# A graph attention layer: loads for two pairs of edge groups, wider node ranges, and the one-hot matrices on the other engines

## The chip, the cores and the metric

The kernel runs on one core of a Trainium2 chip. The metric is the device time of one execution in microseconds, lower is better; the median of several executions is given.

## The reference, cut to what matters

```python
# x (12500, 128), src and dst (200000), dst sorted, edge_attr (200000, 128); H = 8 heads of D = 16
q = (x @ Wq + bq).reshape(N, H, D)
k = (x @ Wk + bk).reshape(N, H, D)
v = (x @ Wv + bv).reshape(N, H, D)
e = (edge_attr @ We).reshape(-1, H, D)
k_e, v_e = k[src] + e, v[src] + e
alpha = jnp.einsum('ehd,ehd->eh', q[dst], k_e) / jnp.sqrt(D)
m = jax.ops.segment_max(alpha, dst, num_segments=N)
a = jnp.exp(alpha - m[dst])
z = jax.ops.segment_sum(a, dst, num_segments=N)
out = jax.ops.segment_sum((a / z[dst])[:, :, None] * v_e, dst, num_segments=N).reshape(N, H * D)
x_r = x @ Wskip + bskip
beta = jax.nn.sigmoid(jnp.concatenate([out, x_r, out - x_r], -1) @ Wbeta)
out = beta * x_r + (1 - beta) * out
y = x + jax.nn.relu(layernorm(out) * ln_gamma + ln_beta)
return layernorm(x + y)
```

## The kernel before

A first stage writes a table of keys and values, and one of queries, to DRAM. Then the sorted edges are worked off in 196 pairs of two groups; a group has four tiles of 128 edges. GpSimd gathers the key and value rows of each tile by `src` (eight indirect DMAs a pair, two pairs of buffers); TensorE projects the edge attributes (`e_ps`), spreads the queries of a window of 128 nodes over the edges with a one-hot matrix of nodes by edges (`hot_ne`), and sums the weighted values back into nodes with one of edges by nodes (`hot_en`). VectorE adds keys and values (`kve`), multiplies, reduces to logits and weights the values; ScalarE does the exponentials and evicts the sums. Each group has a window of nodes of its own, so SyncE loads queries and stores sums once a group; the stores are chained, since their rows overlap. The output of 256 nodes (a unit) is computed between the pairs once their sums are stored; the first row of each window is added in a fix-up at the end ("spot" units). All engines run from fixed programs, coupled by semaphores, in step with the pairs.

Of the kernel before, what the change touches and what calls it, by code (L numbers as in the profile page):

```python
# [46 lines left out]
FP = PAIRS // 2  # L47
FK = GROUPS // FP
# [19 lines left out]
ALL_UNITS = UNITS + 2  # L68
# [8 lines left out]
STEPS = PAIRS + 22  # L77


def plan():  # L80

    at, ready = {}, []
    p0 = 0
    for u in range(ALL_UNITS):
        if u < UNITS:
            done = PAIRS * math.sqrt(min(1.0, (u + 1) * UW / N_NODES))
            p0 = max(p0 + 1, math.ceil(done + 5.2))  # L90
            if p0 < PAIRS + 4:
                p0 += p0 % 2
            ready.append(min(REAL_GROUPS, 2 * p0 - 8))
# [9 lines left out]
    assert last < STEPS and max(ready) == REAL_GROUPS == GROUPS - 1  # L103
    return at, ready
# [15 lines left out]
def build(nc, xT, x, eaT, srcT, dstT, dst, edgeT, w, out):  # L120
    ctx = ExitStack()
    with ctx:
# [13 lines left out]
        first_tab = nc.dram_tensor("first_tab", (GROUPS, AC), F32).ap()  # L136
# [5 lines left out]
        q_ps = [ps(f"q_ps{u}", [P, 512]) for u in range(2)]  # L142
# [4 lines left out]
        row_id = wt_ps[:, 256:257]  # L147
# [29 lines left out]
        first = sb("first", [1, GROUPS])  # L177
        first_b = sb("first_b", [P, GROUPS])
        rel_rows = sb("rel_rows", [PAIRS // 2, 2 * PAIR], BF16)
        bad = sb("bad", [P, 4])  # L180
# [10 lines left out]
        row_b = sb("row_b", [P, 2, 2 * EDGES_G], BF16)  # L191
        q_win = sb("q_win", [P, 4, C])
        hot_ne = sb("hot_ne", [P, 4, EDGES_G])
        dist_en = sb("dist_en", [P, 2, TILES_G, P], BF16)
# [13 lines left out]

        edge_i = sb("edge_i", [FP, 4, FK], I32)
        edge_f = sb("edge_f", [FP, 4, FK])  # L210
        highs = sb("highs", [FP, FK])
        gaps = sb("gaps", [FP, 3, FK])
# [5 lines left out]
        own = sb("own", [FP, 2, PAIRS])  # L218
        own_junk = sb("own_junk", [FP, 2, PAIRS])
        alike = sb("alike", [FP, FK, GROUPS])  # L220
        lower = sb("lower", [FP, FK, GROUPS])
        negs = sb("negs", [FP, 2 + FK])
        scales = sb("scales", [FP, 2 + FK])
# [29 lines left out]
        dst_rows = logit[0:PAIRS // 2, 0:2 * PAIR].bitcast(I32)  # L253
        dst_rows_f = logit[0:PAIRS // 2, 2 * PAIR:4 * PAIR]
# [37 lines left out]
        assert carve[0] <= TILES * H  # L292
        xq = xt_buf[:, :, :].rearrange("p s n -> p (s n)")[:, 0:4 * UW].rearrange("p (s n) -> p s n", s=4)
# [60 lines left out]
        rowid_ok = sem("rowid_ok")  # L354
        sums_ok = sem("sums_ok")
# [107 lines left out]

        def real_tiles(g):
            return max(0, min(TILES_G, REAL_TILES - g * TILES_G))
# [29 lines left out]
        def _(sp):  # L495
# [62 lines left out]
            def load_row(q):  # L558
                if q >= 2:
                    sp.wait_ge(hotne_ok, 2 * q - 2)  # L560
                sp.dma_start(row_b[:, q % 2, :], rel_row[:, q * PAIR:(q + 1) * PAIR].to_broadcast([P, PAIR])
                             ).then_inc(row_ld[q % 2], 16)

            def load_queries(q):
                nodes = [window(2 * q + u) for u in range(2)]
                if q >= 2:
                    sp.wait_ge(q_ok, 2 * q - 2)
                    sp.sem_inc(store_free, 1)
# [4 lines left out]
            def store(g):  # L573
                w0 = window(g)
                if g:
                    sp.wait_ge(sums_st, 16 * g)
                else:
                    sp.wait_ge(zero_st, 32)
                sp.sem_inc(store_free, 1)
                sp.wait_ge(sums_ok, g + 1)  # L580
                sp.dma_start(later_rows[bass.ds(w0, KEPT), :], sums[1:1 + KEPT, g % 4, :]).then_inc(sums_st, 16)

            def store_first(q):
                par = q % 2
                if 2 * q + 1 >= REAL_GROUPS:
                    sp.wait_ge(sums_ok, 2 * q + 2)
                sp.dma_start(first_tab[2 * q:2 * q + 2, :].rearrange("(one u) c -> one u c", one=1),
                             sums[0:1, 2 * par:2 * par + 2, :]).then_inc(rows_st[par], 16)
# [25 lines left out]
            load_row(0)  # L614
            load_edges(1)
            load_row(1)
# [6 lines left out]
            with sp.If(grouped):  # L623
# [4 lines left out]
                load_row(2)  # L628
                held = []
                last_loads = {PAIRS + 4: [u for u in range(UNITS) if ready[u] == REAL_GROUPS]}  # L630
                for q in range(2, STEPS):
                    if q < PAIRS:
                        load_edges(q)
                    if 4 <= q < PAIRS + 4:
                        store(2 * q - 8)
# [8 lines left out]
                    if q + 1 < PAIRS:  # L644
                        load_row(q + 1)
                    if 4 <= q < PAIRS + 4:
                        if 2 * q - 7 < REAL_GROUPS:
                            store(2 * q - 7)
# [17 lines left out]
            with sp.Else():  # L666
# [8 lines left out]
                for p in range(2):  # L675
                    sp.wait_ge(ea_ld[p], 16)
                    sp.wait_ge(row_ld[p], 16)
# [32 lines left out]
        def _(pool):  # L710
# [7 lines left out]
            pool.iota(pair_id[:, :], [[1, PAIRS]], base=0, channel_multiplier=-2,  # L718
# [3 lines left out]
            pool.partition_all_reduce(bad_all[:, :], bad[:, 3:4], P, RMAX).then_inc(bad_ok, 1)  # L722
# [26 lines left out]
            with pool.If(grouped):  # L749
# [10 lines left out]
                pool.wait_ge(sums_st, 16 * REAL_GROUPS)  # L760
# [57 lines left out]
        def _(pe):  # L818
# [14 lines left out]
            pe.matmul(max_ps[:, 0:GROUPS], ones_f[:, :], first[:, :], start=True, stop=True).then_inc(first_mm, 1)  # L833
# [11 lines left out]
            def edge_part(q, par, u, i, first_use):  # L845

                g = 2 * q + u
                if u == 0:
                    pe.wait_ge(ea_ld[par], 16 * (i + 1))
                if not first_use:  # L850
                    pe.wait_ge(kve_ok, kve_count(g - 2))
                for t in range(TILES_G):
                    mm = pe.matmul(e_ps[u][:, t * P:(t + 1) * P],  # L853
                                   ea[:, par, (u * TILES_G + t) * P:(u * TILES_G + t + 1) * P], we[:, :],
                                   start=True, stop=True)
                mm.then_inc(e_ok, 1)

            def q_spread(q, par, u, i, first_use):
                g = 2 * q + u
                if u == 0:  # L860
                    pe.wait_ge(qw_ld[par], 32 * (i + 1))
                pe.wait_ge(hotne_ok, g + 1)
                if not first_use:
                    pe.wait_ge(prod_ok, g - 1)
                for t in range(TILES_G):
                    mm = pe.matmul(q_ps[u][:, t * P:(t + 1) * P], hot_ne[:, 2 * par + u, t * P:(t + 1) * P],  # L866
                                   q_win[:, 2 * par + u, :], start=True, stop=True)
                mm.then_inc(q_ok, 1)
# [27 lines left out]
            def project(u, t):  # L896
# [5 lines left out]
                pe.wait_ge(sums_ok, min(2 * t - 3, GROUPS))  # L902
# [9 lines left out]
            def turn_free(t):  # L912
                pe.wait_ge(sums_ok, min(2 * t - 2, GROUPS))
# [26 lines left out]
            def node_sums(q, par, u, first_use=False):  # L940
                g = 2 * q + u
                s = 2 * par + u
                if u == 0:
                    if seen["xr"]:
                        pe.wait_ge(xr_ev, seen["xr"])
                    if seen["query"]:
                        pe.wait_ge(qrow_ev, seen["query"])
                    for n in due("xr", q + 1):
                        project(n, q + 1)
                    if q + 1 in build:  # L950
                        if q:
                            pe.wait_ge(sums_ok, 2 * q - 1)
                        make_queries(build[q + 1])
                else:
                    if seen["turn"]:
                        pe.wait_ge(bend_ok, seen["turn"])
                    if seen["back"]:
                        pe.wait_ge(row_ev, seen["back"])
                    for n in due("turn", q + 1):
                        turn(n, q + 1)  # L960
                    for n in due("back", q + 1):
                        turn_back(n, q + 1)
# [3 lines left out]
                if not first_use:  # L966
                    pe.wait_ge(sums_ok, g - 1)
                for t in range(TILES_G):
                    mm = pe.matmul(sum_ps[u][:, 0:AC], hot_en[:, s, t, :], wv[:, s, t, :], start=(t == 0),  # L969
                                   stop=(t == TILES_G - 1))  # L970
                mm.then_inc(sum_ok, 1)

            def step(q, par, i, sums=True, first_use=False, last=False):
                if sums:
                    for u in range(2):
                        node_sums(q - 1, 1 - par, u, first_use)
# [11 lines left out]
            with pe.If(grouped):  # L988
# [19 lines left out]
                for u in range(2):  # L1008
                    node_sums(PAIRS - 1, 1, u)
# [3 lines left out]
                def fix_sums():  # L1013
                    pe.wait_ge(mask_ok, 2 * FK + 2)
                    pe.wait_ge(prod_ok, GROUPS)
                    pe.wait_ge(firsts_ok, 2)
                    for k in range(FK):
                        for m in range(FK):
                            mm = pe.matmul(q_ps[k // 2][0:FP, (k % 2) * AC:(k % 2 + 1) * AC], alike[:, m, k:GROUPS:FK],  # L1019
# [807 lines left out]
```

## Time and profile before

| | before |
|---|---|
| median of 3 runs | 2494.48 us (2488.16 to 2494.5) |
| profiled execution, its own time | 2493.5 us |
| its span | 2491.6 us |
| granted TensorE clock, mean | 0.82 |
| TensorE matmul busy | 1719.3 us (69%) |
| VectorE busy | 1749.6 us (70%) |
| ScalarE busy | 1138.4 us (46%) |
| GpSimd busy | 1495.2 us (60%) |
| DMA | 467.49 MB, mean 188 GB/s |

An engine's busy time is the time in its instructions. What is left of the span is waiting or, for "issue", time before an instruction for which the profile shows no other engine. "Remote" is a wait whose releaser the profile cannot name. No engine is busy all the time, so the limit has to be read from the waits.

### The profile page before, as it was taken

The numbers are of one execution on the slowest core, as the hardware profiler recorded it, in microseconds if no ns is written. First come the engines' busy times: TensorE is split into PE (matmuls) and PEld (weight loads), VectorE is DVE, ScalarE is ACT, GpSimd is POOL, SyncE is SP. The second block draws the span as 40 slices with busy tenths as digits, with TensorE's granted clock in tenths as the row PEclk, the third lists the DMA queues.
The fourth block names the chain that finished last, engine by engine and source line by source line (L and its number), as shares of the span: only waits on it lengthen the run. The fifth ranks groups of instructions, "written<-read, shape, count | busy, mean of one in ns | idle before, by whom it ended". The sixth has DMA issues, their size and how long they took to land. (4 is left out here: it accounts for less than half of the span.)

```text
span 2491.6 us, 40995 instructions
## 1 busy us (share of the span) xinstructions
PE 1719.3 (69%) x10469; PEld 1584.6 (64%) x10469; DVE 1749.6 (70%) x3119; ACT 1138.4 (46%) x3611; POOL 1495.2 (60%) x1586
## 2 busy tenths in 40 slices
PE   6577777777667676776676666676766677676764
PEld 5466766667666665666676666666656666666763
DVE  6566666666667666677776777777777777777785
ACT  0134344444444444444544544555455455555556
POOL 0466666666666666666666666666666666666641
PEclk9787888878887888778878888888888888888785
DMA  8666666666666665666566656666666666666651
GB/s 301 216 193 193 198 186 208 192 198 201 195 183 178 186 184 178 184 184 190 177 185 183 192 179 189 185 193 185 181 191 192 190 187 187 199 187 189 191 152 45
DMA packets 298194, 467.49 MB, mean 188 GB/s; under 512 B 49766, under 2 KB 192826, under 8 KB 297862
## 3 DMA queue, kind: packets, MB, share of 16 engines
q1 hardware_dynamic: 222552, 259.24, 33.5%
q0 software_dynamic: 75408, 205.58, 28.9%
q8 instruction: 92, 1.51, 0.3%
q14 instruction: 142, 1.16, 0.1%
HBM read 413.96 MB, written 50.66 MB: 186 GB/s over the span
## 5 line engine op out<-in xcount | busy, mean ns | idle before, releaser
L744 POOL DMA_INDIRECT kv<-kv_tab,src_all x1498 | 1419.5, 948 | 725.8 <-issue 414.8
L969 PE MATMUL sum_ps<-wv,hot_en 128*128 128x136 f32 x3136 | 626.8, 347 | 363.5 <-issue 342.7
L969 PEld LDWEIGHTS sum_ps<-wv,hot_en 128*128 128x128 f32 x3136 | 541.9, 245 | 417.3 <-issue 410.5
L1437 DVE TENSOR_TENSOR kve<-kv,e_ps 128x768 f32<-128x768 f32 (+1 forms) x392 | 419.7, 1082 | 311.3 <-issue 301.6
L853 PE MATMUL e_ps<-we,ea 128*128 128x128 f32 x3136 | 537.2, 342 | 48.7 <-issue 36.4
L853 PEld LDWEIGHTS e_ps<-we,ea 128*128 128x128 f32 x3136 | 524.0, 259 | 65.1 <-issue 53.2
L1095 ACT ACTIVATE dist_en<-iota_n,neg_rel 128x128 bf16<-128x128 f32 x1568 | 497.9, 392 | 44.5 <-issue 44.5
L866 PE MATMUL q_ps<-q_win,hot_ne 128*128 128x128 f32 x3136 | 415.3, 289 | 66.8 <-DMA q_win<-q_tab 55.7
L866 PEld LDWEIGHTS q_ps<-q_win,hot_ne 128*128 128x128 f32 x3136 | 394.0, 204 | 80.7 <-DMA q_win<-q_tab 67.0
L1119 ACT ACTIVATE wt_ps<-logit,used_b 128x64 f32<-128x64 f32 x196 | 61.6, 314 | 697.4 <-issue 687.1
L1496 DVE TENSOR_TENSOR hot_ne<-row_b,wt_ps 128x1024 f32<-128x1024 bf16 x196 | 238.8, 1218 | 135.2 <-DMA row_b<-rel_row 78.4
L1449 DVE TENSOR_TENSOR prod<-q_ps,kve 128x512 f32<-128x512 f32 x392 | 251.4, 682 | 60.6 <-remote 60.3
L1486 DVE TENSOR_TENSOR wv<-kve,wt_ps 128x1024 f32<-128x1024 f32 x196 | 239.3, 1221 | 75.3 <-issue 60.5
L1458 DVE TENSOR_REDUCE logit<-prod 128x64 f32<-128x1024 f32 x196 | 239.0, 1219 | 18.0 <-issue 0.4
L1104 ACT ACTIVATE hot_en<-dist_en 128x512 f32<-128x512 bf16 x392 | 243.7, 622 | 6.2
L1132 ACT COPY sums<-sum_ps 128x136 f32<-128x136 f32 x392 | 99.3, 271 | 295.5 <-issue 128.6
L744 POOL DMA_INDIRECT kv_spare<-kv_tab,src_all x65 | 61.3, 944 | 141.2 <-remote 140.9
L905 PE MATMUL sum_ps<-logit 3*128 3x258 bf16 (+1 forms) x51 | 15.1, 296 | 134.5 <-DMA logit<-sum_tab 65.7
L1109 ACT COPY used_b<-max_ps 128x4 f32<-128x4 f32 x47 | 7.6, 162 | 217.2 <-remote 217.2
L905 PEld LDWEIGHTS sum_ps<-logit 3*128 3x128 bf16 (+1 forms) x51 | 4.8, 94 | 143.2 <-issue 143.2
L1193 ACT ACTIVATE logit<-logit 128x128 f32<-128x128 f32 (+1 forms) x204 | 87.9, 479 | 0.0
L1432 DVE TENSOR_TENSOR kve<-kv,e_ps 128x256 f32<-128x256 f32 x131 | 53.6, 409 | 31.1 <-issue 21.3
(144 smaller groups left out, 1113.2 us busy)
## 6 DMA issues: line engine op xcount, KB each, us to landing
ea<-eaT SPq DMA_DIRECT2D x196, 512.0 KB
row_b<-rel_row SPq DMA_DIRECT2D x196, 256.0 KB
q_win<-q_tab SPq DMA_DIRECT2D x392, 64.0 KB
kv<-kv_tab,src_all POOLq DMA_INDIRECT x1498
sum_tab<-sums SPq DMA_DIRECT2D x391, 59.5 KB
kv_tab<-tab_buf SPq DMA_DIRECT2D x33, 384.0 KB, 3.7
logit<-sum_tab SPq DMA_DIRECT2D x49, 136.0 KB
xt_buf<-xT SPq DMA_DIRECT2D x33, 192.0 KB, 4.2
```

The costliest lines, as they stand in the source:

```text
L744: pool.indirect_dma_start(out=head_rows(q) if u == t == 0 else kv[:, s, t, :], out_offset=None, in_=kv_tab[:, :], in_offset=bass.IndirectO ...
L853: mm = pe.matmul(e_ps[u][:, t * P:(t + 1) * P], ea[:, par, (u * TILES_G + t) * P:(u * TILES_G + t + 1) * P], we[:, :], start=True, stop=True)
L866: mm = pe.matmul(q_ps[u][:, t * P:(t + 1) * P], hot_ne[:, 2 * par + u, t * P:(t + 1) * P], q_win[:, 2 * par + u, :], start=True, stop=True)
L969: mm = pe.matmul(sum_ps[u][:, 0:AC], hot_en[:, s, t, :], wv[:, s, t, :], start=(t == 0), stop=(t == TILES_G - 1))
L1095: last = act.activation(dist_en[:, u, t, :], iota_n[:, :], ACT.Abs, bias=neg_rel[:, bass.ds(g * TILES_G + t, 1)])
L1104: act.activation(hot_en[:, 2 * par + u, :, :], dist_en[:, u, :, :], ACT.Relu, bias=1.0, scale=-1.0).then_inc(hoten_ok, 1)
L1132: act.copy(sums[:, 2 * par + u, :], sum_ps[u][:, 0:AC]).then_inc(sums_ok, 1)
L1437: dve.tensor_tensor(kve[:, s, a:TILES_G, :, :], kv[:, s, a:TILES_G, :].rearrange("p t (a c) -> p t a c", a=2), e4[:, a:TILES_G, :, :].to_b ...
L1449: dve.tensor_tensor(prod[:, u, :].rearrange("p (t c) -> p t c", c=C), q_ps[u][:, :].rearrange("p (t c) -> p t c", c=C), kve[:, s, :, 0, :] ...
L1458: dve.tensor_reduce(ring[:, q % ROUND, :], prod[:, :, :].rearrange("p u (h d) -> p (u h) d", d=D), AX_X, ALU.add).then_inc(logit_ok, 2)
L1486: dve.tensor_tensor(wv[:, s:s + 2, :, 0:C].rearrange("p s t (h d) -> p (s t) h d", d=D), kve[:, s:s + 2, :, 1, :].rearrange("p s t (h d) - ...
L1496: dve.tensor_tensor(hot_ne[:, 2 * par:2 * par + 2, :].rearrange("p u e -> p (u e)"), row_b[:, par, :], row_id.to_broadcast([P, PAIR]), ALU ...
```

## The change

Edge attributes and the row of relative node numbers are loaded for two pairs at once. The first 140 pairs have one window of nodes for the whole pair, the other 56 keep two; so there are 252 windows in place of 392, and the tables of the fix-up at the end have two columns in place of four (one spot unit in place of two). `hot_en` is now made by VectorE in one comparison of 128x1024, `hot_ne` by ScalarE in an Abs and a Relu of 128x1024 each; they were made by ScalarE in eight Abs and two Relu, and by VectorE in one comparison. The products of a pair are one instruction, and the waits on `e_ok`, `hotne_ok`, `q_ok` and `prod_ok` are for a pair. For a wide pair the sums of both groups gather in one bank.

```diff
+WIDE = 140
+WINDOWS = WIDE + 2 * (PAIRS - WIDE)
+REAL_WINDOWS = WINDOWS - 1
+FK = 2
+FP = WINDOWS // FK
...
-            def load_edges(q):
-                if q >= 2:
-                    sp.wait_ge(e_ok, 2 * q - 2)
-                sp.dma_start(ea[:, q % 2, :], eaT[:, q * PAIR:(q + 1) * PAIR]).then_inc(ea_ld[q % 2], 16)
+            def load_edges(b):
+                if b >= 2:
+                    sp.wait_ge(e_ok, 4 * b - 4)
+                sp.dma_start(ea_blocks[b % 2], eaT[:, 2 * b * PAIR:2 * (b + 1) * PAIR]).then_inc(ea_ld[b % 2], 16)
+
+            def load_rows(b):
+                if b >= 2:
+                    sp.wait_ge(hotne_ok, 4 * b - 4)
+                sp.dma_start(row_b[:, b % 2, :], rel_row[:, 2 * b * PAIR:2 * (b + 1) * PAIR].to_broadcast([P, 2 * PAIR])
+                             ).then_inc(row_ld[b % 2], 16)
...
-                for u in range(2):
-                    sp.dma_start(q_win[:, 2 * (q % 2) + u, :], q_tab[bass.ds(nodes[u], P), :]
+                for u in range(parts(q)):
+                    sp.dma_start(q_win[:, 2 * (q % 2) + u, :], q_tab[bass.ds(nodes[2 * q + u], P), :]
                                  ).then_inc(qw_ld[q % 2], 16)
...
-                pe.wait_ge(hoten_ok, g + 1)
-                pe.wait_ge(denom_ok, q + 1)
-                pe.wait_ge(wv_ok, g + 1)
-                if not first_use:
-                    pe.wait_ge(sums_ok, g - 1)
+                    if u == 0:
+                        pe.wait_ge(hoten_ok, 2 * q + 2)
+                        pe.wait_ge(denom_ok, q + 1)
+                        pe.wait_ge(wv_ok, 2 * q + 2)
+                    if not first_use and not (wide and u):
+                        pe.wait_ge(sums_ok, done_by(q - 1, u))
...
-                for t in range(TILES_G):
-                    last = act.activation(dist_en[:, u, t, :], iota_n[:, :], ACT.Abs,
-                                          bias=neg_rel[:, bass.ds(g * TILES_G + t, 1)])
...
-                act.activation(hot_en[:, 2 * par + u, :, :], dist_en[:, u, :, :], ACT.Relu, bias=1.0, scale=-1.0
-                               ).then_inc(hoten_ok, 1)
+            def node_distance(q):
+
+                if q % 2 == 0:
+                    act.wait_ge(row_ld[q // 2 % 2], block_loads(q))
+                if q:
+                    act.wait_ge(hotne_ok, 2 * q)
+                act.activation(dist_ne[:, :], row_b[:, q // 2 % 2, q % 2 * PAIR:(q % 2 + 1) * PAIR], ACT.Abs,
+                               bias=neg_id[:, :]).then_inc(disten_ok, 1)
+
+            def node_one_hot(q):
+                act.wait_ge(disten_ok, q + 1)
+                if q >= 2:
+                    act.wait_ge(q_ok, 2 * q - 2)
+                act.activation(hot_ne[:, 2 * (q % 2):2 * (q % 2) + 2, :].rearrange("p u e -> p (u e)"), dist_ne[:, :], ACT.Relu,
+                               bias=1.0, scale=-1.0).then_inc(hotne_ok, 2)
...
-                edge_distance(q, 0, first == 0)
-                edge_one_hot(q, par, 0, first is None or first >= 2)
-                edge_distance(q, 1, first == 0)
+                if q + 2 < PAIRS:
+                    node_distance(q + 2)
                 unit_part(q)
...
                 weights(q, par, max(1, q // BLOCK), first is None or first >= 2)
-                edge_one_hot(q, par, 1, first is None or first >= 2)
+                if q + 2 < PAIRS:
+                    node_one_hot(q + 2)
...
-                dve.tensor_tensor(hot_ne[:, 2 * par:2 * par + 2, :].rearrange("p u e -> p (u e)"), row_b[:, par, :],
-                                  row_id.to_broadcast([P, PAIR]), ALU.is_equal).then_inc(hotne_ok, 2)
+            def edge_one_hot(q):
+
+                s = 2 * (q % 2)
+                if q >= 2:
+                    dve.wait_ge(sum_ok, before(q - 1))
+                dve.tensor_tensor(hot_en[:, s:s + 2, :, :].rearrange("p s t n -> p (s t) n"),
+                                  neg_rel[:, q * TILES_Q:(q + 1) * TILES_Q].unsqueeze(2).to_broadcast([P, TILES_Q, P]),
+                                  node_id.unsqueeze(1).to_broadcast([P, TILES_Q, P]), ALU.is_equal).then_inc(hoten_ok, 2)
```

## Rows read from the trace of the kernel before

**Rows 1.** Groups of GpSimd, whole span: count | busy, mean | idle before, releasers.

```profile
L744 POOL DMA_INDIRECT kv<-kv_tab,src_all x1498 | 1419.5, 948 | 725.8 <-issue 414.8 <-remote 275.9 <-DMA kv_tab<-tab_buf 22.8
L744 POOL DMA_INDIRECT kv_spare<-kv_tab,src_all x65 | 61.3, 944 | 141.2 <-remote 140.9 <-issue 0.3
L776 POOL DMA_INDIRECT out<-logit,put_i x4 | 3.9, 978 | 38.9 <-ACT logit L1193 38.0 <-issue 0.9
```

**Rows 2.** Timeline in the middle: start, duration, instruction, idle before it.

```profile
1503.33 0.95 POOL L744 DMA_INDIRECT kv<-kv_tab,src_all  x1 [0.30 <-issue]
...
1506.13 1.22 DVE L1437 TENSOR_TENSOR kve<-kv,e_ps 128x1024 f32<-128x1024 f32 x1 [3.49 <-issue]
...
1506.50 0.94 POOL L744 DMA_INDIRECT kv<-kv_tab,src_all  x1 [2.22 <-remote]
```

**Rows 3.** The page's groups, ScalarE's one-hot of edges by nodes.

```profile
L1095 ACT ACTIVATE dist_en<-iota_n,neg_rel 128x128 bf16<-128x128 f32 x1568 | 497.9, 392 | 44.5 <-issue 44.5
...
L1104 ACT ACTIVATE hot_en<-dist_en 128x512 f32<-128x512 bf16 x392 | 243.7, 622 | 6.2
```

More of the change, by code:

```diff
@@ L67 @@
 UNITS = OUT_BLOCKS // 2
-ALL_UNITS = UNITS + 2
+ALL_UNITS = UNITS + FK // 2
 UW = 2 * P
@@ L77, with parts, before, done_by @@
 STEPS = PAIRS + 22
+def parts(q):
+    return 1 if q < WIDE else 2
+def before(q):
+    return min(q, WIDE) + 2 * max(0, q - WIDE)
+def done_by(q, u):
+    return before(q) + min(u + 1, parts(q))
 def plan():
@@ L92, in plan @@
                 p0 += p0 % 2
-            ready.append(min(REAL_GROUPS, 2 * p0 - 8))
+            ready.append(min(REAL_WINDOWS, before(min(p0 - 4, PAIRS))))
         else:
@@ L102, in plan @@
     last = max(max(steps) for steps in at.values())
-    assert last < STEPS and max(ready) == REAL_GROUPS == GROUPS - 1
+    assert last < STEPS and max(ready) == REAL_WINDOWS
     return at, ready
@@ L141, in build @@
         e_ps = [ps(f"e_ps{u}", [P, 512]) for u in range(2)]
-        q_ps = [ps(f"q_ps{u}", [P, 512]) for u in range(2)]
+        q_all = ps("q_all", [P, 1024])
+        q_ps = [q_all[:, 512 * u:512 * (u + 1)] for u in range(2)]
         sum_ps = [ps(f"sum_ps{u}", [P, 512]) for u in range(2)]
@@ L176, in build @@
         neg_rel = sb("neg_rel", [P, TILES])
[L177 to L180, printed above, removed]
+        first = sb("first", [1, WINDOWS])
+        first_b = sb("first_b", [P, WINDOWS])
+        rel_rows = sb("rel_rows", [HALF, 2 * PAIR], BF16)
+        bad = sb("bad", [P, 5])
         bad_all = sb("bad_all", [P, 1])
@@ L206, in build @@
         ends = sb("ends", [P, 2])
[L209 to L212, printed above, removed]
+        edge_i = sb("edge_i", [FP, EDGE_ROWS, FK], I32)
+        edge_f = sb("edge_f", [FP, EDGE_ROWS, FK])
+        highs = sb("highs", [HALF, 4])
+        over = sb("over", [HALF, 4])
+        gaps = sb("gaps", [FP, 2, FK])
         unit_end = sb("unit_end", [FP, 1])
@@ L462, in kve_count, with edge_block, block_loads, windows_loaded @@
             return 3 * (g // 2) + 2 + g % 2
+        def edge_block(q):
+            return ea_blocks[q // 2 % 2][:, q % 2 * PAIR:(q % 2 + 1) * PAIR]
+        def block_loads(q):
+            return 16 * (q // 4 + 1)
+        def windows_loaded(q):
+            return 16 * sum(parts(p) for p in range(q % 2, q + 1, 2))
+        def evicted(q, u):
+            return done_by(q, u) if q < PAIRS else WINDOWS
         def real_tiles(g):
@@ L564, in load_queries @@
+            def load_rows(b):
[3 more added lines that the diff above has]
+                             ).then_inc(row_ld[b % 2], 16)
+            nodes = {}
             def load_queries(q):
-                nodes = [window(2 * q + u) for u in range(2)]
+                for u in range(parts(q)):
+                    nodes[2 * q + u] = window(2 * q + u)
@@ L566, in load_queries, with store @@
                 if q >= 2:
                     sp.wait_ge(q_ok, 2 * q - 2)
-                    sp.sem_inc(store_free, 1)
-                for u in range(2):
-                    sp.dma_start(q_win[:, 2 * (q % 2) + u, :], q_tab[bass.ds(nodes[u], P), :]
+                for u in range(parts(q)):
+                    sp.dma_start(q_win[:, 2 * (q % 2) + u, :], q_tab[bass.ds(nodes[2 * q + u], P), :]
                                  ).then_inc(qw_ld[q % 2], 16)
[L573 to L576, printed above, removed]
+            def store(q, u):
+                w = before(q) + u
+                w0 = nodes.pop(2 * q + u)
+                if w:
+                    sp.wait_ge(sums_st, 16 * w)
@@ L587, in store_first @@
-                sp.dma_start(first_tab[2 * q:2 * q + 2, :].rearrange("(one u) c -> one u c", one=1),
-                             sums[0:1, 2 * par:2 * par + 2, :]).then_inc(rows_st[par], 16)
+                n = parts(q)
+                if q == PAIRS - 1:
+                    sp.wait_ge(sums_ok, WINDOWS)
+                sp.dma_start(first_tab[before(q):before(q) + n, :].rearrange("(one u) c -> one u c", one=1),
+                             sums[0:1, 2 * par:2 * par + n, :]).then_inc(rows_st[par], 16)
@@ L627, in _ @@
                     load_nodes(r)
-                load_row(2)
+                for r in range(TSLOTS):
+                    sp.wait_ge(tab_st[r], 16 * len(range(r, TAB_ROUNDS, TSLOTS)))
+                load_edges(1)
+                load_rows(1)
                 held = []
-                last_loads = {PAIRS + 4: [u for u in range(UNITS) if ready[u] == REAL_GROUPS]}
+                last_loads = {PAIRS + 4: [u for u in range(UNITS) if ready[u] == REAL_WINDOWS]}
                 for q in range(2, STEPS):
-                    if q < PAIRS:
-                        load_edges(q)
+                    if q % 2 and q + 1 < PAIRS:
+                        load_edges((q + 1) // 2)
                     if 4 <= q < PAIRS + 4:
-                        store(2 * q - 8)
+                        store(q - 4, 0)
                     if q - 5 in build:
@@ L643, in _ @@
                         load_nodes(build[q + 1])
-                    if q + 1 < PAIRS:
-                        load_row(q + 1)
+                    if q % 2 and q + 1 < PAIRS:
+                        load_rows((q + 1) // 2)
                     if 4 <= q < PAIRS + 4:
-                        if 2 * q - 7 < REAL_GROUPS:
-                            store(2 * q - 7)
+                        if parts(q - 4) == 2 and q - 4 < PAIRS - 1:
+                            store(q - 4, 1)
                         store_first(q - 4)
@@ L674, in _ @@
                     queries_landed(r)
-                for p in range(2):
-                    sp.wait_ge(ea_ld[p], 16)
-                    sp.wait_ge(row_ld[p], 16)
+                sp.wait_ge(ea_ld[0], 16)
+                sp.wait_ge(row_ld[0], 16)
                 sp.wait_ge(zero_st, 32)
@@ L832, in _ @@
             pe.wait_ge(cast_ok, 1)
-            pe.matmul(max_ps[:, 0:GROUPS], ones_f[:, :], first[:, :], start=True, stop=True).then_inc(first_mm, 1)
+            pe.matmul(max_ps[:, 0:WINDOWS], ones_f[:, :], first[:, :], start=True, stop=True).then_inc(first_mm, 1)
             for r in range(5, TAB_ROUNDS):
@@ L847, in edge_part @@
                 g = 2 * q + u
-                if u == 0:
-                    pe.wait_ge(ea_ld[par], 16 * (i + 1))
+                if u == 0 and q % 2 == 0:
+                    pe.wait_ge(ea_ld[q // 2 % 2], block_loads(q))
                 if not first_use:
@@ new lines, in queries_and_skips, with turns @@
+            def queries_and_skips(q):
+                if seen["xr"]:
+                    pe.wait_ge(xr_ev, seen["xr"])
+                if seen["query"]:
+                    pe.wait_ge(qrow_ev, seen["query"])
+                for n in due("xr", q + 1):
+                    project(n, q + 1)
+                if q + 1 in build:
+                    if q:
+                        pe.wait_ge(sums_ok, done_by(q - 1, 0))
+                    make_queries(build[q + 1])
+            def turns(q):
+                if seen["turn"]:
+                    pe.wait_ge(bend_ok, seen["turn"])
+                if seen["back"]:
+                    pe.wait_ge(row_ev, seen["back"])
+                for n in due("turn", q + 1):
+                    turn(n, q + 1)
+                for n in due("back", q + 1):
+                    turn_back(n, q + 1)
@@ new lines, in node_sums @@
+            def node_sums(q, par, first_use=False):
+                wide = parts(q) == 1
+                queries_and_skips(q)
+                if wide:
+                    turns(q)
+                for u in range(2):
+                    if u and not wide:
+                        turns(q)
+                    if u == 0:
+                        pe.wait_ge(hoten_ok, 2 * q + 2)
[3 more added lines that the diff above has]
+                        pe.wait_ge(sums_ok, done_by(q - 1, u))
+                    for t in range(TILES_G):
+                        mm = pe.matmul(sum_ps[1 if wide else u][:, 0:AC], hot_en[:, 2 * par + u, t, :], wv[:, 2 * par + u, t, :],
+                                       start=(t == 0 and not (wide and u)), stop=(t == TILES_G - 1 and not (wide and u == 0)))
+                    if u or not wide:
+                        mm.then_inc(sum_ok, 1)
@@ L973, in step @@
             def step(q, par, i, sums=True, first_use=False, last=False):
                 if sums:
-                    for u in range(2):
-                        node_sums(q - 1, 1 - par, u, first_use)
+                    node_sums(q - 1, 1 - par, first_use)
                 if not last:
@@ L1007, in _ @@
                     step(q, q % 2, q // 2, last=q == PAIRS - 1)
-                for u in range(2):
-                    node_sums(PAIRS - 1, 1, u)
+                node_sums(PAIRS - 1, 1)
                 top_row(TOPS - 1)
@@ L1086, in _ @@
             act.wait_ge(setup, 5)
-            def edge_distance(q, u, first_use=False):
-                g = 2 * q + u
-                if not first_use:
-                    act.wait_ge(hoten_ok, g - 1)
-                for t in range(TILES_G):
-                    last = act.activation(dist_en[:, u, t, :], iota_n[:, :], ACT.Abs,
-                                          bias=neg_rel[:, bass.ds(g * TILES_G + t, 1)])
-                last.then_inc(disten_ok, 1)
-            def edge_one_hot(q, par, u, reuse):
-                g = 2 * q + u
-                act.wait_ge(disten_ok, g + 1)
-                if reuse:
-                    act.wait_ge(sum_ok, g - 3)
-                act.activation(hot_en[:, 2 * par + u, :, :], dist_en[:, u, :, :], ACT.Relu, bias=1.0, scale=-1.0
-                               ).then_inc(hoten_ok, 1)
+            def node_distance(q):
+                if q % 2 == 0:
+                    act.wait_ge(row_ld[q // 2 % 2], block_loads(q))
+                if q:
+                    act.wait_ge(hotne_ok, 2 * q)
[7 more added lines that the diff above has]
+                               bias=1.0, scale=-1.0).then_inc(hotne_ok, 2)
             def maximum_out(m, cols):
@@ L1121, in weights, with sums_out @@
                 if reuse:
-                    act.wait_ge(sum_ok, 2 * q - 2)
+                    act.wait_ge(sum_ok, before(q - 1))
                 act.activation(wv[:, 2 * par:2 * par + 2, :, C:AC].rearrange("p a t h -> p (a t) h"), scores,
                                ACT.Exp, bias=used_b[:, q:q + 1]).then_inc(denom_ok, 1)
-            def sums_out(q, par, u, i=None):
-                g = 2 * q + u
-                act.wait_ge(sum_ok, g + 1)
-                if i is not None:
-                    act.wait_ge(sums_st, 16 * (g - 3))
-                    act.wait_ge(rows_st[par], 16 * i)
-                act.copy(sums[:, 2 * par + u, :], sum_ps[u][:, 0:AC]).then_inc(sums_ok, 1)
+            def sums_out(q, par, i=None):
+                for u in range(parts(q)):
+                    act.wait_ge(sum_ok, before(q) + u + 1)
+                    if i is not None:
+                        act.wait_ge(sums_st, 16 * done_by(q - 2, u))
+                        act.wait_ge(rows_st[par], 16 * i)
+                    act.copy(sums[:, 2 * par + u, :], sum_ps[u if parts(q) == 2 else 1][:, 0:AC]).then_inc(sums_ok, 1)
             def see(u):
@@ L1222, in spot_out_of_bank @@
                 act.wait_ge(spot_mm, 1)
-                for v in range(2):
+                for v in range(FK // 2):
                     u = UNITS + v
@@ L1231, in step @@
                 if stores:
-                    for u in range(2):
-                        sums_out(q - 2, par, u, i - 1 if first is None else None)
+                    sums_out(q - 2, par, i - 1 if first is None else None)
                 banks_out(q)
@@ L1244, in step @@
                 weights(q, par, max(1, q // BLOCK), first is None or first >= 2)
-                edge_one_hot(q, par, 1, first is None or first >= 2)
+                if q + 2 < PAIRS:
+                    node_one_hot(q + 2)
             with act.If(grouped):
+                act.mul(neg_id[:, :], part_id[:, :], -1.0).then_inc(rowid_ok, 1)
+                act.wait_ge(rowid_ok, 1)
+                for q in range(2):
+                    node_distance(q)
+                    node_one_hot(q)
                 for q in range(ROUND):
@@ L1264, in _ @@
                     if t < PAIRS + 2:
-                        for u in range(2):
-                            sums_out(t - 2, t % 2, u, (t - 2) // 2)
+                        sums_out(t - 2, t % 2, (t - 2) // 2)
                     banks_out(t)
@@ L1369, in _ @@
             dve.wait_ge(gap_ok, 4)
+            dve.tensor_reduce(bad[0:HALF, 3:4], over[:, :], AX_X, ALU.max).then_inc(low_ok, 1)
             dve.tensor_reduce(bad[0:FP, 2:3], gaps[:, :, :].rearrange("p a k -> p (a k)"), AX_X, ALU.max).then_inc(low_ok, 1)
@@ L1439, in keys_values, with products @@
                                   e4[:, a:TILES_G, :, :].to_broadcast([P, TILES_G - a, 2, C]), ALU.add).then_inc(kve_ok, 1)
-            def products(q, par, u, first_use):
-                g = 2 * q + u
-                s = 2 * par + u
-                dve.wait_ge(q_ok, g + 1)
-                dve.wait_ge(kve_ok, kve_count(g))
-                if not (first_use and par == 0):
-                    dve.wait_ge(logit_ok, g - 1)
-                dve.tensor_tensor(prod[:, u, :].rearrange("p (t c) -> p t c", c=C),
-                                  q_ps[u][:, :].rearrange("p (t c) -> p t c", c=C),
-                                  kve[:, s, :, 0, :], ALU.mult).then_inc(prod_ok, 1)
+            def products(q, par):
+                s = 2 * par
+                dve.wait_ge(q_ok, 2 * q + 2)
+                dve.wait_ge(kve_ok, kve_count(2 * q + 1))
+                if q:
+                    dve.wait_ge(logit_ok, 2 * q)
+                dve.tensor_tensor(prod[:, :, :].rearrange("p u (t c) -> p (u t) c", c=C),
+                                  q_all[:, :].rearrange("p (t c) -> p t c", c=C),
+                                  kve[:, s:s + 2, :, 0, :].rearrange("p s t c -> p (s t) c"), ALU.mult).then_inc(prod_ok, 2)
             def logits(q):
@@ L1592, in step @@
                     keys_values(q, par, u, i, reuse)
-                for u in range(2):
-                    products(q, par, u, first == 0)
+                products(q, par)
                 logits(q)
@@ L1603, in step @@
                 weighted(q, par, reuse)
-                if ahead:
-                    node_one_hot(q + 2, par, i + 1)
+                if q + 1 < PAIRS:
+                    edge_one_hot(q + 1)
                 unit_part(q)
             with dve.If(grouped):
-                dve.tensor_copy(row_id, part_id[:, :]).then_inc(rowid_ok, 1)
-                dve.wait_ge(rowid_ok, 1)
-                for q in range(2):
-                    node_one_hot(q, q, 0, False)
+                dve.tensor_scalar(node_id, iota_n[:, :], -1.0, None, ALU.mult).then_inc(node_ok, 1)
+                dve.wait_ge(node_ok, 1)
+                edge_one_hot(0)
                 for q in range(ROUND):
@@ L1619, in _ @@
                                       ALU.mult).then_inc(mask_ok, 1)
-                for c in range(2):
-                    dve.tensor_scalar(own[:, c, :], pair_id[:, :], float(c), None, ALU.is_equal).then_inc(mask_ok, 1)
+                for k in range(FK):
+                    dve.tensor_scalar(own[:, k, :], pair_id[:, :], edge_f[:, 4, k:k + 1], None, ALU.is_equal
+                                      ).then_inc(mask_ok, 1)
                 for i in range(1, rounds - 1):
@@ L1626, in lower_by_pair @@
                 def lower_by_pair(a, b):
-                    dve.wait_ge(mask_ok, 2 * FK + 2)
+                    dve.wait_ge(mask_ok, 3 * FK)
                     dve.wait_ge(negm_ok, b // BLOCK - 1)
-                    by_pair = lower[:, :, 2 * a:2 * b].rearrange("p k (j u) -> p k j u", u=2)
+                    if a < WIDE:
+                        dve.tensor_tensor(lower[:, :, a:WIDE], lower[:, :, a:WIDE], used_b[0:FP, a:WIDE].unsqueeze(1).to_broadcast(
+                            [FP, FK, WIDE - a]), ALU.add).then_inc(mask_ok, 1)
+                    a = max(a, WIDE)
+                    by_pair = lower[:, :, before(a):before(b)].rearrange("p k (j u) -> p k j u", u=2)
                     dve.tensor_tensor(by_pair, by_pair, used_b[0:FP, a:b].unsqueeze(1).unsqueeze(3).to_broadcast(
@@ L1637, in _ @@
                     if q == PAIRS - 2:
-                        dve.wait_ge(mask_ok, 2 * FK + 3)
-                        dve.tensor_reduce(early_min[:, 0, :], lower[:, :, 0:2 * EARLY_PAIRS], AX_X, ALU.min
+                        dve.wait_ge(mask_ok, 3 * FK + 2)
+                        dve.tensor_reduce(early_min[:, 0, :], lower[:, :, 0:before(EARLY_PAIRS)], AX_X, ALU.min
                                           ).then_inc(mask_ok, 1)
@@ L1644, in own_scales @@
                     lower_by_pair(EARLY_PAIRS, PAIRS)
-                    for c in range(2):
-                        dve.tensor_tensor_reduce(own_junk[:, c, :], own[:, c, :], used_b[0:FP, :], 1.0, 0.0, ALU.mult,
-                                                 ALU.add, negs[:, c:c + 1]).then_inc(negs_ok, 1)
-                    dve.wait_ge(mask_ok, 2 * FK + 5)
+                    for k in range(FK):
+                        dve.tensor_tensor_reduce(own_junk[:, k, :], own[:, k, :], used_b[0:FP, :], 1.0, 0.0, ALU.mult,
+                                                 ALU.add, negs[:, k:k + 1]).then_inc(negs_ok, 1)
+                    dve.wait_ge(mask_ok, 3 * FK + 4)
                     dve.wait_ge(lows_ok, TOPS - 1)
                     dve.tensor_reduce(spread[:, 1:2], lows[:, :], AX_X, ALU.max).then_inc(wide_steps, 1)
-                    dve.tensor_reduce(early_min[:, 1, :], lower[:, :, 2 * EARLY_PAIRS:GROUPS], AX_X, ALU.min
+                    dve.tensor_reduce(early_min[:, 1, :], lower[:, :, before(EARLY_PAIRS):WINDOWS], AX_X, ALU.min
                                       ).then_inc(mask_ok, 1)
-                    dve.wait_ge(mask_ok, 2 * FK + 6)
-                    dve.tensor_tensor(negs[:, 2:2 + FK], early_min[:, 0, :], early_min[:, 1, :], ALU.min
+                    dve.wait_ge(mask_ok, 3 * FK + 5)
+                    dve.tensor_tensor(negs[:, FK:2 * FK], early_min[:, 0, :], early_min[:, 1, :], ALU.min
                                       ).then_inc(negs_ok, 1)
@@ L1659, in scale_firsts @@
                     dve.wait_ge(firsts_ld, 16)
-                    for c in range(2):
-                        dve.tensor_scalar(firsts[:, 2 * c:2 * c + 2, :], firsts[:, 2 * c:2 * c + 2, :], scales[:, c:c + 1],
-                                          None, ALU.mult).then_inc(firsts_ok, 1)
+                    for k in range(FK):
+                        dve.tensor_scalar(firsts[:, k, :], firsts[:, k, :], scales[:, k:k + 1], None, ALU.mult
+                                          ).then_inc(firsts_ok, 1)
                     dve.wait_ge(end_ok, 1)
@@ L1802 @@
     dst[:N_EDGES] = inputs["dst"]
-    first = dst[::EDGES_G]
-    stored = np.full(GROUPS, 2 * ROWS, np.int32)
-    for u, groups in enumerate(plan()[1]):
-        if groups < REAL_GROUPS:
-            stored[u * FK] = first[groups]
-    edges = np.stack([first, np.append(first[1:], 2 * ROWS), np.append(-1, first[:-1]), stored]).astype(np.int32)
+    group = dst[::EDGES_G]
+    starts = [2 * q + u for q in range(PAIRS) for u in range(parts(q))]
+    first = group[starts]
+    stored = np.full(WINDOWS, 2 * ROWS, np.int32)
+    for u, count in enumerate(plan()[1]):
+        if count < REAL_WINDOWS:
+            stored[u * FK] = first[count]
+    pair_of = np.array([g // 2 for g in starts], np.int32)
+    edges = np.zeros((FP, EDGE_ROWS, FK), np.int32)
+    for k, row in enumerate((first, np.append(first[1:], 2 * ROWS), np.append(-1, first[:-1]), stored, pair_of)):
+        edges[:, k, :] = row.reshape(FP, FK)
+    edges[:HALF, 5:7] = group[[starts[before(g // 2) + min(g % 2, parts(g // 2) - 1)] for g in range(GROUPS)]].reshape(HALF, 2, 2)
+    edges[:HALF, 7:9] = np.append(group[1:], 2 * ROWS).reshape(HALF, 2, 2)
     arrays = {
```

165 lines of the change are left out of this document (68 added, 97 removed).

## The prediction

> GpSimd's gathers bound the kernel where the change acts. The two groups of gathers take 1419.5 + 61.3 us and the idle time before them 725.8 + 141.2 us, 2347.8 us of a span of 2491.6 [rows 1]; only 22.8 us of that is a wait for the tables. The rest is a fixed cadence: 0.95 us for a gather, 0.30 us to the next one, and about 2.2 us before the first gather of a pair, some 11.8 us a pair [rows 1, 2]. Waits for VectorE or TensorE hardly occur among them. VectorE, in contrast, sits idle for 3.49 us until about 2 us after a last gather [rows 2], as if for its landing.
>
> The change leaves all 1563 gathers as they are. ScalarE loses 497.9 + 243.7 us of one-hot work [rows 3] and gains two operations of 1024 columns a pair, by the slope between those two rows about 1 us each: roughly 350 us off its busy time, none of it on the path. VectorE changes one 1024-wide comparison for another. Merged products save a tenth of a microsecond a pair. 139 stores and 140 query loads go away, and half the edge and row loads become one of twice the size; this frees the sync queue, which is not the bound either. So the middle keeps its 2325 us. At the end half of each set of four gathers and scatters goes: four of about 1.28 us lie on the path [rows 1], with one output unit less, together some 6 us. Setup gets a few small operations, under 1 us.
>
> Sum: 2494.5 - 6 - 1, rounded, 2487 us.
>
> The strongest way to a slower kernel: the wait before each pair's first gather is the landing of the gathers before it, and a load of 1 MB beside it lengthens that wait, by 0.5 us in each second pair, 98 x 0.5 = 49 us, for about 2536 us; a late row load, which now holds ScalarE before the exponentials, would work the same way once the slack of a pair is used up. The lighter DMA traffic could also shorten that wait.
>
> I predict 2487 us, range 2466 to 2515; faster by over 0.3% 0.42, within 0.3% 0.33, slower 0.25.

## The result and the profile after

The kernel after takes 40574.76 us, the median of 10 runs (40569.24 to 40580.03), against 2493.62 us for the kernel before (10 runs, 2488.16 to 2499.11). The ratio is 16.2765, 95% interval 16.2606 to 16.2923. The profiled execution took 40571.39 us, with a span of 40569.6 us.

The head of the page after (busy time, share of the span, number of instructions):

```profile
span 40569.6 us, 222561 instructions
## 1 busy us (share of the span) xinstructions
PE 8702.8 (21%) x32268; PEld 7179.4 (18%) x32268; DVE 14380.8 (35%) x37787; ACT 689.6 (2%) x2599; POOL 9713.6 (24%) x12555
...
PEclk5555555555555555555555555555555555555555
```

222561 instructions ran, in place of 40995 for the same 200000 edges: this is not the same work done slower, it is other work. The page's costliest groups say which:

```profile
L1764 DVE TENSOR_TENSOR kve<-kv,e_ps 128x256 f32<-128x256 f32 x1568 | 660.1, 421 | 20105.8 <-DMA g_old_max<-max_tab,g_idx 20105.8
L1106 PE MATMUL q_all<-ident,kve 128*128 128x128 f32 x25088 | 5851.4, 427 | 8826.3 <-DVE kve L1768 8826.3
L839 POOL DMA_INDIRECT sum_tab<-sums,g_put x1568 | 1592.6, 1016 | 23839.4 <-DVE sums L1802 23839.4
```

All three stand in a second program that the source has for edges that aren't grouped by node: a loop over the 1568 tiles of 128 edges, one tile after the other, which gathers the old sums and maxima of the tile's nodes from DRAM, updates them and scatters them back. The gathers of [rows 1] (now L784) and the one-hots that the change moved (`hot_ne` on ScalarE, L1146 and L1153, `hot_en` on VectorE, L1552) don't occur in the profile after at all. GpSimd's timeline from 50 to 95 us shows the switch (start, duration, instruction, idle before it):

```profile
57.91 0.38 POOL L762 PARTITION_ALL_REDUCE bad_all<-bad  x1 [48.00 <-DVE bad L1436]
86.26 0.37 POOL L807 PARTITION_ALL_REDUCE spread<-spread  x1 [27.97 <-DVE spread L1743]
```

L762 reduces `bad`, the greatest violation of a set of conditions under which the pairs may be run, and VectorE makes `flag` of it (`bad_all <= 0`). Before, the gathers of the pairs followed there, from 78.70 us on; here nothing does. What L807 waited for is VectorE's L1743, which writes `spread` in the Else branch. From it comes `wide`, which calls for the loop over tiles.

The stages after: from the start to the branch, the loop over tiles (ahead of it the rest of the query table and the clearing of the sums), the output of 98 blocks. Columns: window in us, length, busy time (number) of PE, PEld, DVE, ACT and POOL, granted TensorE clock, DMA share, GB/s.

```profile
0.00:88.00 88.00, 55.70 (x200) 44.37 (x200) 55.30 (x155) 5.70 (x7) 2.83 (x11) 0.96 0.87 295
88.00:39244.00 39156.00, 8455.69 (x31582) 7041.37 (x31582) 13999.23 (x36077) 355.96 (x1618) 9710.76 (x12544) 0.53 0.07 17
39244.00:40569.00 1325.00, 191.37 (x487) 93.69 (x486) 326.30 (x1556) 327.92 (x974) 0.00 (x0) 0.50 0.05 15
```

39156 of 40569 us lie in the second stage, nearly all of them in the loop. One turn of it, from GpSimd's scatter to its next one, in the timeline:

```profile
20002.83 1.02 POOL L839 DMA_INDIRECT sum_tab<-sums,g_put  x1 [15.20 <-DVE sums L1802]
20004.15 1.00 POOL L839 DMA_INDIRECT max_tab<-g_max,g_put  x1 [0.30 <-issue]
...
20006.51 0.18 POOL L826 COPY g_idx<-src_all 128x1 int32 x1 [1.36 <-DMA max_tab<-g_max,g_put]
...
20011.48 0.95 POOL L832 DMA_INDIRECT g_old_max<-max_tab,g_idx  x1 [0.30 <-issue]
20014.48 0.42 DVE L1764 TENSOR_TENSOR kve<-kv,e_ps 128x256 f32<-128x256 f32 x1 [12.57 <-DMA g_old_max<-max_tab,g_idx]
...
20024.72 0.22 ACT L1335 ACTIVATE g_exp<-g_exp 128x16 f32<-128x16 f32 x1 [24.55 <-DVE g_exp L1788]
...
20027.60 1.01 POOL L839 DMA_INDIRECT sum_tab<-sums,g_put  x1 [15.17 <-DVE sums L1802]
```

Scatter to scatter is 24.77 us: 3.68 us for two scatters and their landing, 5.92 us for indices and four gathers, 2.05 us until the last gather has landed, 13.12 us of arithmetic up to the next scatter. No two tiles overlap: by the source, GpSimd gathers for a tile only when the scatters of the tile before have landed, since both may hold the same nodes. Over the run, L1764 starts from 207.7 to 39219.2 us, 24.9 us a tile. The Trainium skill, "DMA: Bandwidth & Descriptors", section "Anatomy of one DMA — SWDGE (gpsimd) path", puts the fixed cost of a DMA issued by GpSimd at about 2.0 us, to which its bytes are added. The profile's median from issue to landing for the small scatters of this loop, its last number, agrees:

```profile
sum_tab<-sums,g_put POOLq DMA_INDIRECT x1568, 2.2
```

### The profile page after: what moved, and what is told of

Read it like the earlier page. It is cut to its first block, busy times and chain, and to the rows that moved or that the text cites. A ratio compares the mean times of both kernels' runs of the same rounds, so it can differ in the third digit from the quotient of the medians.

```text
span 40569.6 us, 222561 instructions
## 1 busy us (share of the span) xinstructions
PE 8702.8 (21%) x32268; PEld 7179.4 (18%) x32268; DVE 14380.8 (35%) x37787; ACT 689.6 (2%) x2599; POOL 9713.6 (24%) x12555
## 4 chain that ended last, share of the span: by engine, by line
DVE 27%; DMA 20%; PE 18%; issue 16%; POOL 14%; ACT 2%; POOLq 1%; DVEq 0%; SPq 0%; ACTq 0%
PE q_all L1106 14%; DMA g_old_max<-max_tab,g_idx 11%; DMA max_tab<-g_max,g_put 8%; POOL kv L832 8%; DVE kve L1784 5%; DVE g_max L1785 5%; POOL sums L832 4%; PE sum_ps L1110 3%; DVE kve L1768 3%; DVE kve L1780 3%; DVE kve L1782 3%; DVE kve L1764 2%; POOL sum_tab L839 2%; DVE sums L1802 1%; DVE wv L1792 1%
## 5 line engine op out<-in xcount | busy, mean ns | idle before, releaser
L1764 DVE TENSOR_TENSOR kve<-kv,e_ps 128x256 f32<-128x256 f32 x1568 | 660.1, 421 | 20105.8 <-DMA g_old_max<-max_tab,g_idx 20105.8
L1106 PE MATMUL q_all<-ident,kve 128*128 128x128 f32 x25088 | 5851.4, 427 | 8826.3 <-DVE kve L1768 8826.3
L839 POOL DMA_INDIRECT sum_tab<-sums,g_put x1568 | 1592.6, 1016 | 23839.4 <-DVE sums L1802 23839.4
L1106 PEld LDWEIGHTS q_all<-ident,kve 128*128 128x128 f32 x25088 | 5425.1, 328 | 9288.2 <-DVE kve L1768 9288.2
L1780 DVE TENSOR_TENSOR kve<-q_all,hot_ne 128x512 f32<-128x512 f32 x1568 | 1084.2, 691 | 2818.1 <-PE q_all L1106 2818.1
L1784 DVE TENSOR_TENSOR kve<-kve,hot_ne 128x1024 f32<-128x1024 f32 x1568 | 1919.4, 1224 | 53.3
L1785 DVE TENSOR_REDUCE g_max<-kve 128x8 f32<-128x1024 f32 x1568 | 1912.9, 1220 | 53.9
L832 POOL DMA_INDIRECT kv<-kv_tab,g_idx x1568 | 1576.1, 1005 | 1284.8 <-POOL g_idx L827 1284.8
L839 POOL DMA_INDIRECT max_tab<-g_max,g_put x1568 | 1571.4, 1002 | 639.1 <-issue 639.1
L832 POOL DMA_INDIRECT kv<-q_tab,g_idx x1568 | 1525.0, 973 | 477.7 <-issue 477.7
L832 POOL DMA_INDIRECT sums<-sum_tab,g_idx x1568 | 1486.9, 948 | 477.9 <-issue 477.9
L1782 DVE TENSOR_TENSOR kve<-q_all,hot_ne 128x512 f32<-128x512 f32 x1568 | 1083.7, 691 | 53.3
```

The costliest lines, as they stand in the source:

```text
L832: pool.indirect_dma_start(out=to, out_offset=None, in_=table[:, :], in_offset=bass.IndirectOffsetOnAxis(ap=g_idx[:, col:col + 1], axis=0), ...
L839: pool.indirect_dma_start(out=table[:, :], out_offset=bass.IndirectOffsetOnAxis(ap=g_put[:, :], axis=0), in_=of, in_offset=None, bounds_ch ...
L1106: mm = pe.matmul(q_ps[h // 4][:, (h % 4) * P:(h % 4 + 1) * P], g_own[:, h, :], ident[:, :], start=True, stop=True)
L1764: link(dve.tensor_tensor(g_kve, g_kv.rearrange("p (a c) -> p a c", a=2), e_ps[0][:, 0:C].unsqueeze(1).to_broadcast([P, 2, C]), ALU.add))
L1780: link(dve.tensor_tensor(g_peers[:, 0:4, :], q_ps[0][:, :].rearrange("p (h e) -> p h e", e=P), g_same.unsqueeze(1).to_broadcast([P, 4, P]) ...
L1782: link(dve.tensor_tensor(g_peers[:, 4:H, :], q_ps[1][:, :].rearrange("p (h e) -> p h e", e=P), g_same.unsqueeze(1).to_broadcast([P, 4, P]) ...
```

## Why the condition fails: read from the source

These are the parts of the conditions that meet here, cut from the code on the host and on VectorE (the comments with numbers are added):

```python
FP = WINDOWS // FK                      # before: 392 // 4 = 98, after: 252 // 2 = 126
stored = np.full(WINDOWS, 2 * ROWS, np.int32)     # the mark "no unit ends here": 25344
for u, count in enumerate(plan()[1]):
    if count < REAL_WINDOWS:
        stored[u * FK] = first[count]
...
unit_end = part_id[0:FP] * UW + (UW - 1)          # 256 p + 255
gaps[:, 1, :] = unit_end - edge_f[:, 3, :]        # minus stored; must be <= 0
```

Row p of the table asks whether output unit p ends no later than the first node that isn't yet stored. Units exist only for p up to 48; all rows after these hold the mark 2 x ROWS = 25344 and should pass whatever they are compared with. With 98 rows the greatest unit end is 256 x 97 + 255 = 25087, below the mark. With 126 rows it is 256 x 125 + 255 = 32255. Rows 99 to 125 (25599 to 32255) exceed the mark, the greatest gap is 32255 - 25344 = 6911, and `bad` is positive: a false alarm from rows that stand for no unit. That was theory A, so far only read from the source. Rivals: B, the windows of whole pairs are really too wide, or too far apart, for the 112 rows kept; C, the check on the spread of the maxima at the very end. C would need the pairs to run first, and the timeline above already speaks against it.

## Experiments

**One number on the host mended** (e1_mark). The whole change stays; the mark becomes greater than every unit end.

```diff
-    stored = np.full(WINDOWS, 2 * ROWS, np.int32)
+    stored = np.full(WINDOWS, 4 * ROWS, np.int32)
```

> The kernel after with one number of its host table changed: the mark for 'no unit ends here' is 4 x ROWS = 50688 in place of 2 x ROWS = 25344. Theory A (a false alarm of the guard: rows 99 to 125 of the table, which exist only since it has 126 rows in place of 98, have unit ends of 256 x 99 + 255 = 25599 to 32255, above the mark, so the flag says 'not grouped' and the kernel takes the general loop of 1568 tiles at about 25 us each): with the higher mark the guard passes, the pairs are run, and the time falls from 40575 us to the range forecast at first, 2466 to 2515 us. Rival B (windows of a whole pair are too wide, or their firsts too far apart, for the 112 rows kept): the guard still fires and the time stays at 40575 us. Rival C (the final check on the spread of the maxima): the pairs and then the general loop, which adds to about 42900 us.

Measured: 2460.44 us, median of 4 runs (2458.35 to 2463.78), beside 2493.38 us for the kernel before; ratio 0.9867, 95% interval 0.9847 to 0.9888. All of the factor of 16 is gone with one number, so B and C fall, and A stands. The time is also below the range that A had put down, 2466 to 2515 us, so that part of the expectation missed. The head of its page:

```profile
span 2456.6 us, 35080 instructions
## 1 busy us (share of the span) xinstructions
PE 1784.5 (73%) x10434; PEld 1614.3 (66%) x10434; DVE 1722.8 (70%) x2897; ACT 805.7 (33%) x1889; POOL 1492.0 (61%) x1580
```

**The same false alarm in the kernel before** (e2_low). No part of the change; the mark is lowered below the unit ends of half the rows.

```diff
-    stored = np.full(GROUPS, 2 * ROWS, np.int32)
+    stored = np.full(GROUPS, ROWS, np.int32)
```

> The kernel before with the same mark lowered from 2 x ROWS = 25344 to ROWS = 12672, so that rows 49 to 97 of its 98-row table (unit ends 12799 to 25087) lie above it. Theory A: the flag turns off in the kernel before too, the general loop runs, and the time is that of the kernel after within 1% (40200 to 41000 us), with none of the windows, loads or one-hots of the change in it. If the changed windows, loads or one-hots themselves were what is slow, the kernel before would stay near 2493 us.

Measured: 40625.61 us in one execution, 0.1% from the kernel after. The first line of its page, and its second stage in the same columns as above:

```profile
span 40623.8 us, 222561 instructions
...
88.00:39295.00 39207.00, 8455.84 (x31581) 7041.53 (x31581) 14006.15 (x36077) 355.27 (x1617) 9710.89 (x12544) 0.53 0.07 17
```

The 222561 instructions, VectorE's 36077 and GpSimd's 12544 among them, are the same numbers as after. The old kernel reaches the new time by failing the condition alone; the windows, loads and one-hots of the change are not needed for it.

**What the change does once the pairs run**, from the mended kernel's trace. The waits of GpSimd's gathers before (in total, number, longest, us), then those of the mended kernel:

```profile
POOL kv L744 <- issue: 414.8, 1361, 0.3
POOL kv L744 <- remote: 275.9, 128, 2.4
POOL kv_spare L744 <- remote: 140.9, 64, 2.3
...
POOL kv L744 <- PE q_ps L866: 9.0, 1, 9.0
...
POOL kv L744 <- DVE kve L1437: 3.3, 7, 1.5
```

```profile
POOL kv L784 <- issue: 409.3, 1339, 0.4
POOL kv L784 <- remote: 254.3, 124, 4.3
POOL kv_spare L784 <- remote: 129.4, 63, 2.2
...
POOL kv L784 <- DVE kve L1494: 15.6, 33, 2.1
...
POOL kv L784 <- PE q_all L908: 5.5, 1, 5.5
...
POOL kv_spare L784 <- DVE kve L1494: 2.2, 1, 2.2
```

The stages by GpSimd's first and last gather, before and then mended (columns as above):

```profile
0.00:78.70 78.70, 55.36 (x200) 44.09 (x200) 54.82 (x149) 9.06 (x15) 2.46 (x11) 1.00 0.90 310
78.70:2403.80 2325.10, 1621.77 (x10048) 1506.20 (x10049) 1636.04 (x2730) 1075.33 (x3417) 1480.87 (x1563) 0.82 0.63 188
2403.80:2491.60 87.80, 42.14 (x223) 34.33 (x222) 58.75 (x242) 53.97 (x179) 11.91 (x13) 0.65 0.23 64
```

```profile
0.00:81.10 81.10, 55.01 (x200) 44.08 (x200) 55.46 (x152) 5.91 (x8) 2.46 (x10) 0.99 0.90 308
81.10:2380.80 2299.70, 1696.27 (x10062) 1544.88 (x10063) 1614.37 (x2529) 756.56 (x1738) 1483.13 (x1563) 0.81 0.59 183
2380.80:2456.60 75.80, 33.18 (x174) 25.38 (x173) 52.97 (x217) 43.22 (x143) 6.38 (x8) 0.67 0.18 50
```

The setup is 2.4 us longer, the middle 25.4 us shorter, the end 12.0 us shorter, together 35.0 us of span. These stages come from one profiled execution of each kernel. In the middle GpSimd does the same 1563 gathers in nearly the same busy time, and its cadence holds. What shrinks is the idle time between the gathers, by 27.6 us (from 867.0 us less the first wait of 22.8 us, to 841.6 us less 25.0 us). The remote waits, which come about once a pair, fall by 33.1 us, from 416.8 us in 192 waits (2.17 us each) to 383.7 us in 187 (2.05 us each); a single wait for TensorE falls from 9.0 to 5.5 us and the "issue" part by 5.5 us, while waits put down to VectorE grow by 14.5 us. Moved bytes fall from 467.49 to 449.01 MB and packets from 298194 to 231808. That the lighter traffic is what shortens the remote waits was argued, not tested.

The setup's 2.4 us are hardly more than executions of the same instructions differ by: the kernel after and the mended kernel run the same ones up to GpSimd's reduction of `bad`, which starts at 57.91 us in one profile and at 55.69 us in the other.

At the end, these are GpSimd's waits before its two sets of gathers, its reduction and the final scatters, before and then mended:

```profile
POOL kv L756 <- DVE kve L1437: 9.9, 1, 9.9
POOL kv L762 <- DMA sum_tab<-sums: 16.2, 1, 16.2
POOL spread L767 <- DVE spread L1664: 5.7, 1, 5.7
POOL out L776 <- ACT logit L1193: 38.0, 1, 38.0
```

```profile
POOL kv L796 <- DVE kve L1494: 8.7, 1, 8.7
POOL kv L802 <- DMA sum_tab<-sums: 18.3, 1, 18.3
POOL spread L807 <- DVE spread L1724: 8.2, 1, 8.2
POOL out L816 <- DMA out<-logit: 30.0, 1, 30.0
```

```profile
L816 POOL DMA_INDIRECT out<-logit,put_i x2 | 2.1, 1026 | 30.3 <-DMA out<-logit 30.0 <-issue 0.3
```

Four gathers fewer save 4.9 us, but the waits right behind them grow by 4.6 us together (16.2 to 18.3 and 5.7 to 8.2 us), so the gathers gave next to nothing. The 12.0 us are the wait before the scatters, 8.0 us shorter, two scatters fewer, 2.5 us, and 1.2 us at the first wait. That the 8.0 us are the spot unit that is gone fits the source; no run tests it alone.

ScalarE's one-hot of nodes by edges, in the place of [rows 3], is

```profile
L1146 ACT ACTIVATE dist_ne<-row_b,neg_id 128x1024 bf16<-128x1024 bf16 x196 | 225.6, 1151 | 102.9 <-issue 69.3
...
L1153 ACT ACTIVATE hot_ne<-dist_ne 128x1024 f32<-128x1024 bf16 x196 | 204.0, 1041 | 0.2
```

## Why the prediction was wrong

The main cause of the measured time is a branch, not a cost. Before the pairs are run, the kernel checks a table of conditions. The change halves the columns of this table and so raises its rows from 98 to 126, but leaves the mark for "nothing to compare" at 25344. Rows 99 to 125 compare unit ends of 25599 to 32255 with it, the condition fails by up to 6911, and the kernel skips the pairs and takes its loop for ungrouped edges: 1568 tiles in series at 24.9 us, some 39000 of 40569 us. With that one number raised and the whole change kept (the mended kernel, below), the kernel took 2460.44 us; with the number lowered in the kernel before, that one took 40625.61 us.

- "So the middle keeps its 2325 us" is the step that failed; the middle is the stretch from GpSimd's first gather of the pairs to its last. The step took for granted that the branch into the pairs is still taken. The profile before can't show this: there the other branch never runs. The full diff did show it, in the lines that set FP, FK and `stored`, next to the comparison with `unit_end`. The forecast read these lines only for their durations ("setup gets a few small operations, under 1 us"), not for the value they compute.
- The sum of 2487 us, its range of 2466 to 2515 us and its rival of 2536 us (the larger loads lengthen a wait of the gathers) therefore all describe a program that did not run. No chance at all had been given to the fallback, though a source with a second program behind a flag, and a diff that rewrites the flag's inputs, call for one.
- The rest can be judged on the mended kernel. Its 2460.44 us are 1.3% less than before, and lie below the forecast's range too, by some 6 us.
- That GpSimd's gathers, at a fixed cadence, bind the middle fits the mended kernel: the same 1563 gathers, the same 0.95 us each, almost the same busy time of GpSimd (1480.87 us before, 1483.13 us mended), and one wait of some 2 us about once a pair. No run changed the gathers alone.
- That this middle would then keep its length was wrong by 25.4 us even with the number mended. The forecast held the wait of 2.2 us a pair fixed in its sum and named lighter traffic only as a possibility; the wait measured 2.05 us in place of 2.17 us, 33.1 us less in all, of which waits put down to VectorE took back 14.5 us. Why the wait is shorter stays open: traffic fell from 467.49 to 449.01 MB, but no run changed the traffic alone.
- The end was put at 6 us less and measured 12.0 us less, and the sum had its terms wrong. It put most of the 6 us on four gathers and scatters of about 1.28 us each. Four gathers and two scatters went, but the waits behind the gathers grew by nearly what the gathers had taken. What counted was the wait before the final scatters, 38.0 us before and 30.0 us mended, the two scatters, 2.5 us, and 1.2 us of the wait before the first gathers. The one output unit less, in the forecast the small part of 6 us, is the likely source of the 8.0 us.
- Setup was put at under 1 us more, yet the sum takes 1 us off for it: by its own terms it should be 2494.5 - 6 + 1, about 2489.5 us. In the profiles the setup is 2.4 us longer, while the same setup code reached the same operation 2.2 us apart in two other profiles, so the size of this term is not known.
- ScalarE's two operations were put at about 1 us each and measured 1151 and 1041 ns; its busy time fell from 1138.4 to 805.7 us, by 333 us where 350 had been said. As said, this was off the path: the profile shows no wait of the gathers for ScalarE. The stores that go away are 140, not 139 (391 before, 251 mended), which changes nothing in the sum.
- The slower ways, an exposed load of 1 MB or a late row load, don't show in the gathers' waits: the longest wait of a gather without a named releaser grew from 2.4 to 4.3 us, but it was a single one, and their total fell. The price of 0.5 us in each second pair came from no row; nothing like it shows in the mended kernel.

## What to carry to other kernels

Where a kernel has a guard with a slow path behind it, first compute the guard for the new constants, and give the slow path a chance and a time of its own. A mark such as "twice the rows of the node table" is tied to the shape of the table it stands in, so a change of the table's shape must move it, or be kept from comparing the rows that carry it. After an outlier of this size look at the number of instructions and at which lines don't occur before any cost is discussed.

## What the runs showed of the hardware

The granted TensorE clock fell from 0.96 before the branch to 0.53 in the loop over tiles and 0.50 in the output blocks, that is to the lower of its two levels, 1.2 GHz, nearly throughout; the kernel before, sent into the same loop by the lowered mark, showed 0.53 and 0.50 too. TensorE was busy 8456 of the 39156 us of that stage, in three short bursts a tile, which in the turn shown have 5.4 to 8.3 us of idle time ahead of them. The 128x128 projections `e_ps<-we,ea` took 501 ns each there, and 342 ns in the kernel before at a mean clock of 0.82. The Trainium skill, "TensorE: Matmul & The Clock Gate", section "Part 1: The HAM clock gate (the "warmup" mystery)", says that the half-rate clock is the default and that activity releases it, and the rows agree: 0.96 where TensorE was busy 55.7 of 88 us, 0.53 where it was busy 8456 of 39156 us. The clock is not what makes the loop slow: as an estimate, halving all 8456 us of TensorE's busy time there would be worth at most 4228 of 39156 us.
